# GpSimd's tables put at the head of its program, and the last batch's second scores and maxima taken pair by pair

### What is the reference?

```python
def reference(x, itok_B_3_7, itok_B_0_2, ...):
    x = x + attn(cond(x, L0_cond_weight, itok_B_3_7), Wq, Wk, Wv, Wo, cos, sin)
    x = x + ffn(cond2(x, itok_B_0_2, W, lora_A, lora_B_w), W_base, b_base, W_router, A, B)
    return x

def attn(c, Wq, Wk, Wv, Wo, cos, sin):          # 32 heads of 16, 8 groups of keys and values
    q, k, v = rope(c @ Wq), rope(c @ Wk), c @ Wv
    scores = where(causal, -inf, q . k)
    return (softmax(scores / sqrt(16)) . v) @ Wo

def ffn(y, W_base, b_base, W_router, A, B):     # top 2 of 8 experts, rank 16
    w = softmax over the two best of y @ W_router.T, placed by expert
    return y @ W_base.T + b_base + sum over e of w[e] * (y @ A[e].T) @ B[e].T * 2
```

### What was edited?

GpSimd's `tables()` is called before `split_xt(0)` instead of behind it. In the last batch `scores_early` goes pair by pair: the three passes and the mask of one pair, then a signal, then the next pair; VectorE's `maxima_early` waits for each pair's own signal. `keep_busy(14)` becomes `keep_busy(4)`.

```diff
+        pair_masked = sem("pair_masked")
...
+            tables()
             split_xt(0)
-            tables()
             split_condition(1, 0)
...
             def maxima_early(t):
-                dve.wait_ge(masked, 2 * t + 2)
+                if t < LAST:
+                    dve.wait_ge(masked, 2 * t + 2)
                 for j in range(PAIRS):
+                    if t == LAST:
+                        dve.wait_ge(pair_masked, j + 1)
                     nc.vector.tensor_reduce(max_block(t, 1)[:, j, :], s_ps[j][:, 0:LATE].rearrange("p (b s) -> p b s", s=TILE),
                                             AX_X, ALU.max, apply_transpose=True).then_inc(maxed, 1)
...
             def scores_early(t):
 
+                if t == LAST:
+                    return early_by_pair()
...
-            def mask(t, cols):
+            def early_by_pair():
+
+                for j in range(PAIRS):
+                    pe.wait_ge(exped, 8 * LAST + j + 1)
+                    for n, (key, query) in enumerate(passes(k_pad[LAST % 2], q_t[LAST % 2])):
+                        nc.tensor.matmul(s_ps[j][:, 0:LATE], line(key)[tile_rows(j), 0:P],
+                                         line(query)[tile_rows(j), 0:LATE], start=(n == 0), stop=False)
+                    mask(LAST, slice(0, LATE), (j,)).then_inc(pair_masked, 1)
+
+            def mask(t, cols, pairs=range(PAIRS)):
...
                 for u in range(2):
-                    for j in range(PAIRS):
+                    for j in pairs:
...
             less_maxima(7, 0)
-            keep_busy(14)
+            keep_busy(4)
             scores_early(7)
```

### What does the profiler show before the change?

How to read it: one execution, slowest core, us unless ns; L and a number is a source line. 1 busy time by engine, 2 the same in 40 slices (tenths; PEclk the granted TensorE clock), 3 DMA queues, 4 the chain that set the end, 5 groups by cost and what they waited for, 6 DMA issues and landing times.

```text
span 227.9 us, 4767 instructions
## 1 busy us (share of the span) xinstructions
PE 205.0 (90%) x1701; PEld 162.0 (71%) x1701; DVE 169.2 (74%) x476; ACT 111.1 (49%) x255; POOL 94.6 (41%) x106
## 2 busy tenths in 40 slices
PE   0079999999989999999999999999999998799994
PEld 0079988868657877775878676868786865666784
DVE  1642956587498869787888697869786979997963
ACT  4724854456946453754574637273644363222210
POOL 0170086085397800492697046706780071002020
PEclk9999999999999999999999999999999999999999
DMA  5999590600600640016202801100110030002011
GB/s 144 341 402 360 173 309 18 219 6 10 220 3 0 148 155 0 6 46 202 77 13 96 238 5 31 63 3 12 41 54 3 1 71 36 13 0 95 0 47 49
DMA packets 18412, 21.12 MB, mean 93 GB/s; under 512 B 5844, under 2 KB 9940, under 8 KB 18388
## 3 DMA queue, kind: packets, MB, share of 16 engines
q1 hardware_dynamic: 18388, 20.81, 28.1%
HBM read 18.71 MB, written 2.10 MB: 91 GB/s over the span
## 4 chain that ended last, share of the span: by engine, by line
PE 79%; DVE 7%; ACT 5%; DMA 2%; issue 2%; POOL 1%; SPq 1%; DVEq 0%; POOLq 0%; ACTq 0%
PE bank L1352 13%; PE bank L1357 12%; PE bank L1353 11%; PE bank L1463 4%; PE bank L1447 4%; PE bank L1464 3%; PE bank L1465 3%; PE bank L1363 3%; PE bank L1423 3%; PE bank L1377 3%; PE bank L1630 2%; PE bank L1639 2%; DMA stage_d<-ffn_t 2%; PE bank L1631 2%; PE bank L1632 2%
## 5 line engine op out<-in xcount | busy, mean ns | idle before, releaser
L394 POOL TENSOR_TENSOR cond_w_lo<-stage_d,cond_w_hi 128x512 fp32r<-128x512 f32 x16 | 21.2, 1336 | 21.9 <-ACT cond_w_hi L526 21.8
L413 POOL TENSOR_TENSOR rope_b<-rope_a,rope_b 128x512 f32<-128x512 f32 (+1 forms) x16 | 14.1, 898 | 38.1 <-DVE rope_b L1001 38.1
L906 DVE TRANSPOSE_TENSOR_REDUCE max_both<-bank 128x16 f32<-128x512 f32 x32 | 20.1, 684 | 4.6 <-PE bank L1397 4.4
L1352 PE MATMUL bank<-qkv_w_hi,c_t_hi 128*128 128x512 f32 (+1 forms) x64 | 21.2, 349 | 1.3 <-DVE c_t_lo L833 1.3
L1352 PE MATMUL bank<-fused_w_hi,late 128*128 128x324 f32 (+2 forms) x68 | 21.0, 322 | 1.4 <-ACT late L526 1.4
L394 POOL TENSOR_TENSOR cond_w_lo<-cond_raw,cond_w_hi 128x512 fp32r<-128x512 f32 x12 | 15.3, 1285 | 13.4 <-ACT cond_w_hi L526 13.4
L1353 PE MATMUL bank<-qkv_w_lo,c_t_hi 128*128 128x512 f32 (+1 forms) x64 | 20.4, 335 | 0.0
L1353 PE MATMUL bank<-fused_w_lo,late 128*128 128x324 f32 (+2 forms) x68 | 19.9, 306 | 0.0
L649 ACT ACTIVATE stage_a<-bank 128x512 f32<-128x512 f32 x32 | 16.5, 604 | 6.4 <-PE bank L1423 6.3
L422 POOL TENSOR_TENSOR x_bias<-x,bias_row 128x512 f32<-128x512 f32 x8 | 10.3, 1288 | 18.1 <-DVE out_sb L1122 17.9
L1639 PE MATMUL bank<-ident 128*128 128x128 f32 x32 | 5.6, 354 | 12.9 <-POOL ident L370 12.9
(11 more groups left out here) (172 smaller groups left out, 610.5 us busy)
## 6 DMA issues: line engine op xcount, KB each, us to landing
stage_d<-cond_w_t SPq DMA_DIRECT2D x4, 1024.0 KB, 5.6
cond_raw<-cond_w_t SPq DMA_DIRECT2D x3, 1024.0 KB, 6.1
xt_raw<-x_t SPq DMA_DIRECT2D x8, 256.0 KB, 5.9
x_nat<-x SPq DMA_DIRECT2D x8, 256.0 KB, 2.7
out<-out_sb SPq DMA_DIRECT2D x8, 256.0 KB, 2.1
stage_a<-w_qkv SPq DMA_DIRECT2D x4, 384.0 KB, 7.1
stage_d<-ffn_t SPq DMA_DIRECT2D x4, 324.0 KB, 3.8
cond_raw<-cond_w_t SPq DMA_DIRECT2D x4, 256.0 KB, 5.1
```

The source lines that it names most:

```text
L394: pool.tensor_tensor(cond_w.lo[:, k, :], cond_raw[g % 2][:, k, :], f32(cond_w.hi[:, k, :]), ALU.subtract).then_inc(cond_lo, 1)
L413: pool.tensor_tensor(qk[:, at:at + w], rope_a[:, at:at + w], rope_b[:, at:at + w], ALU.add).then_inc(qk_ready, 1)
L906: nc.vector.tensor_reduce(max_both[:, j, :, :].rearrange("p a b -> p (a b)"), s_ps[j][:, :].rearrange("p (b s) -> p b s", s=TILE), AX_X, A ...
L1352: nc.tensor.matmul(out, lhs.hi[:, k, :], rhs.hi[:, k, cols], start=(k == 0), stop=False)
```

### What were the times without the change?

| | |
|---|---|
| time, median of 3 runs | 230.5 us |
| profiled execution, its own time | 229.64 us |
| its span | 227.9 us |
| TensorE busy | 205.0 us (90%) |
| VectorE busy | 169.2 us (74%) |
| ScalarE busy | 111.1 us (49%) |
| GpSimd busy | 94.6 us (41%) |
| granted TensorE clock | 1.00 |
| the 14 products of `keep_busy` | start 197.74, 1.70 us |

### What was expected?

The prediction took TensorE's wait for the identity to bound the head, then the transfers, with TensorE nearly always busy behind; 230.5 - 7.0 (head) - 0.2 (last batch) = 223.3 us, range 221.8 to 225.8.

### Faster or slower?

The edit saved 2.5% of the run time.

The kernel after takes 224.66 us (median of 4 runs, 223.61 to 225.46) against 230.38 us (4 runs, 229.81 to 230.53): a ratio of 0.9754, 95% interval 0.9709 to 0.9798, so 5.7 us faster. That is 1.4 us above the forecast of 223.3 us. The profiled execution took 223.61 us with a span of 221.8 us; the three others had spans of 222.7 to 223.6 us. Their mean granted clock was 0.991 in the profiled one and 0.983 to 0.985 in the others, where the kernel before had 1.00.

The account below looks back on a forecast made before the run.

Parts of the forecast that it names:

- only the identity held TensorE back at the start: Kernel start: TensorE waits only for the identity, made after the split of x, so the warm-up runs from 12.90 us.
- the warm-up would begin near 2 us: Kernel start: with tables first, the identity is there about 2 us after the start and the warm-up ends near 8.
- the head is worth 7.0 us: Start of the kernel: ScalarE goes on at about 12.9 instead of 20.27, at most 7.4 us, taken as 7.0.
- the microsecond to be lost at the transfer of the projection weights: Head: ScalarE reaches w_qkv at about 15.5, its pieces land from 16.6 us, so it loses about 1 us.
- the products of the head would not fall to half clock: Head, 12 to 18 us of products: the 223.3 us forecast assumes no half pace there; otherwise 231.5 us.
- strongest way to a loss: Head: warm-up ends before a thinly filled stretch, clock falls, products run at half pace, giving 231.5 us; chance of slower 0.03.
- the maxima taken pair by pair give 0.2 us: Last batch: VectorE, free at 200.9, takes the first three pairs' maxima before 201.17; 0.2 to 0.3 us, counted as 0.2.
- the ten products ran inside a wait and return nothing: Last batch on TensorE: the ten bf16 products, 1.2 us of 1.70, ran inside the wait; removing them gains nothing.

### Why was the forecast right on the head and wrong on the tail?

**The main cause.** With the tables moved alone the kernel took 222.59 us against 230.39 before, 7.8 us less. The two changes to the last batch then took 2 us of it back: with all three the kernel took 224.66 us, and 224.37 us when it was timed again. The loss is TensorE's clock, and it comes from the ten filler products (the identity times itself, result unread) that were taken out of TensorE's list ahead of the last batch's early scores. With ten products fewer TensorE stands still for 0.48 us ahead of the first early score, and the granted clock falls to 0.50 (1.2 GHz) over the output projection behind the scores, whose products then start 0.43 us apart instead of 0.23. With five of the ten put back and all the rest kept the clock stayed at 0.999 to 1.00 and the kernel took 222.66 us. That the forecast came within 1.4 us is partly luck: it was too small by up to 0.8 us on the gain of the head, and it left out a loss of some 2 us in the last batch.

**That only the identity held TensorE back at the start, and that the warm-up would begin near 2 us: right.** It began at 1.92 us instead of 12.90. ScalarE, which had stood still for 7.40 us, took the first fused product at 12.80 where 12.9 was forecast.

**That the head is worth 7.0 us: right in kind, too small by 0.4 to 0.8.** With the tables moved alone the time fell by 7.8 us, with an interval of 6.4 to 8.6 that holds 7.0 too; the trace of the whole change is clearer. The term that was mis-sized is the microsecond to be lost at the transfer of the projection weights. They were forecast to land at 16.6 us, but ScalarE could go on with them at 15.95 after a wait of 0.35 us, and its two waits behind them (0.98 and 0.15 us before) were gone. The first projection of the queries started at 22.84 instead of 30.49, which is 7.65 us. The shift then reached the last batch almost whole: 7.56 us at the subtraction of its late maxima.

**That the products of the head would not fall to half clock: right.** The windows of the kernel after show a granted clock of 1.00 all through the head, with waits of 0.64 and 0.86 us among its products. The forecast's strongest way to a loss was a fall to half clock in this head. It named the right mechanism, but looked for it at the wrong end of the kernel.

**That the maxima taken pair by pair give 0.2 us: the step on VectorE was right, the gain did not reach the time.** VectorE started the maxima of the early scores 0.38 us earlier, counted from the subtraction of the late maxima. But the transpose of the maxima stands in TensorE's list behind eight products of the output projection, so in the kernel with pairs and fourteen products they were ready at 195.01 and taken at 195.53. The kernel before shows the same limit: the maxima were ready at 202.95 (202.66 + 0.29) and their transpose started at 203.07, 0.22 us behind the start of the eighth product, at the same pace as the products themselves. So TensorE's list set the turn already, and the forecast did not look at it. The stretch from the late subtraction to the early one was 7.40 us instead of 7.47, and the measured time was not lower: 222.94 us with the pairs and fourteen products, 222.59 without the pairs.

**That the ten products ran inside a wait and return nothing: this is the step that failed.** It is true that taking them out shortens nothing. But they kept TensorE busy through the wait, and the clock stayed up with them. Without them, with the tables moved and the scores in the old order, the kernel took 223.39 us at mean clocks of 0.990 to 0.992, 0.8 us more than with all fourteen; the span was some 1.3 us longer. The wait ahead of the first score was 0.47 us there. The forecast counted their time and did not ask what TensorE would do in their place.

**Why the whole change loses more than that.** The fall of the clock has two lengths. In one execution of the kernel after it lasted from about 194.0 to about 197.4 us, and the stretch from the late subtraction to the early one took 8.99 us. In another it began during the early scores, lasted to about 199.0, and the stretch took 10.21 us. By their mean clocks two of its eight runs were of the short kind (clocks of 0.990 and 0.991, 223.60 and 223.61 us) and six of the long (0.983 to 0.985, 224.25 to 225.46 us). With the old order of scores all four runs were of the short kind, and with pairs but the tables left late nine of ten were. The Trainium skill, TensorE: Matmul & The Clock Gate, Part 1, "What's actually happening", says that the monitor which sets the clock runs freely and is not reset by a kernel's start, and that the point of a change varies for this reason. The two lengths in one kernel fit that, but no run here shows where the monitor stood. Which part of the order, of the filler and of the place in time makes the long kind frequent is not shown: no run here moved the stretch in time alone.

**Short waits came before the fall.** The waits of TensorE ahead of it were 1.28 and 0.48 us, and the same 1.28 us without the 0.48 us left the clock at 1.00. The Trainium skill, TensorE: Matmul & The Clock Gate, "A second HAM failure mode: psum-queue depth-cycling", has a kernel whose clock swings because TensorE idles briefly but often between groups of products. This case's trace agrees in that no wait was long; it differs in that there were two such waits and a single fall, with no swinging.

### What carries over to other kernels?

Filler products inside a wait are judged by the granted clock of the stretch behind them, not by their own time: leave as many as end where the real work can start (here 9 were enough; they end at 191.52 with the first score at 191.45, and 4 were too few). Read the clock of all runs, since one profile showed only the milder of two forms. A head in which one engine's first task waits for data is the place to look for constants that others need: moving some 4.4 us of tables (0.74 to 5.11 us) ahead of it gave 7.8 us. And when a result is made ready earlier, look whether the taker's own list has it earlier too.

### What did the runs show that was not expected?

- Halving the clock over some 3.4 us of dense products cost about 1.3 us of span (221.5 to 221.8 against 220.2 to 220.5 us); in its long form, with the products of the stretch at half pace until 199.0, the span came to 222.4 to 223.6 us in six runs.
- Two waits in the head, 0.64 and 0.86 us long and some 11 us apart, left the clock at 1.00, while 1.28 and 0.48 us close together in the last batch did not. The length of a single wait does not tell.
- The measured time is longer than the span, and not by the same amount in all kernels. In all 22 runs with a fallen clock (0.993 and below) it was 1.73 to 1.86 us longer. In runs with the clock at 0.998 to 1.00 it was mostly more: 2.0 to 2.6 us with the tables alone and with nine products, 2.8 to 3.0 us with pairs and fourteen products, 1.7 to 2.9 us in the kernel before. So the times show less than the spans of what the fall cost: 0.7 us by time and 1.55 us by span with the tables left late, 0.8 and 1.25 us with the tables moved and the old order. Why this rest differs is not shown. Differences of 0.3 us in time between such kernels are not read as work on the chip.
